# Eight slot one-hot columns per instruction in 16 bits, attention steps written out, the gate's function table loaded early, and the output-weight setup placed behind the first turns

## The chip, the cores and the metric

The kernel runs on one core of one Trainium2 chip. Times are device microseconds (us) of one launch. The runs of the kernel before took 849.07, 849.39 and 851.77 us, median 849.39. A traced execution of the same program took 843.71 us, of which 841.6 us are the span that the trace covers.

Engines are called PE (TensorE; its weight loads are listed apart as PEld), DVE (VectorE), ACT (ScalarE), POOL (GpSimd) and SP (SyncE, which only issues transfers). Each runs its own list of instructions in order, and they meet at semaphores.

## The reference

A small language-model layer on 32 sequences of 128 tokens: a hashed embedding, one block of causal attention with 16 heads, and a mixture of 8 experts of which each token takes two.

```python
def tok(ids, weight, proj):                       # 16384 buckets, rank 64 -> 256
    h1, h2 = (ids * 31 + 7) % 16384, (ids * 131 + 13) % 16384
    return 0.5 * (weight[h1] @ proj + weight[h2] @ proj)

def attn(x, ln_w, ln_b, wq, wk, wv, wo):          # 16 heads of 16, causal, softmax
    y = layernorm(x, ln_w, ln_b)
    q, k, v = y @ wq, y @ wk, y @ wv
    return softmax(q k^T / 4 + causal) v @ wo + x

def ffn(x, router_w, gate_w, up_w, down_w):       # 8 experts, inner width 704
    probs = softmax(x @ router_w.T)
    top_w, top_idx = top_k(probs, 2)
    h = silu(x @ gate_w[e].T) * (x @ up_w[e].T)   # for the two chosen experts e
    return sum over e of top_w[e] * (h @ down_w[e].T)

h = tok(x, weight, proj)
h = h + attn(layernorm(h), ...)
h = h + ffn(layernorm(h), ...)
```

## The kernel before

The work has four stages on one core, and every engine's list is written by hand, engine by engine; there is no scheduler.

**Setup.** SP loads tokens, the projection and the attention weights; DVE builds constants (among them `iota_h`, the numbers 0 to 127 in 16 bits) and hashes; POOL gathers the first embedding rows with indirect transfers. Then the function `setup`, which PE, ACT and DVE each have, folds the layer norm and the router into the weights. On PE it turns the output weights `wo_s` (L677) and the projection, multiplies the folded projections (L684, L687) and biases (L694, L698), multiplies the turned weights with the centred router (L705, six products of two passes each), and computes a constant row from the value bias (L711). `setup` stands inside the first step, ahead of the logits of sequence 0 (L850).

**Attention.** `run_sequences` runs 38 steps. In one step the engines work on up to seven sequences at once, each in another phase: `early` (embedding and projection, L835), `front` (turn, queries and keys, L803, L818), `mid` (scores, L724 and L729, in two halves), `back` (weighted values), `chosen` (output, router) and `past`. PE works at the step's parts in a fixed order, beginning with the scores of `mid` (the first L724 of a step) and ending with L850. DVE takes row maxima (L1222), one scaling of the embedding (L1338) and differences (L1230); the second half of the scores waits for those. Steps 4 to 25 (by the index of `mid`) are a hardware loop of two steps a turn, on every engine; there the targets of the waits are computed in registers. The steps before and after are written out with constant targets:

```python
straight(-3, 4)
with eng.Fori(2, (EARLY + 2) // 2) as k:      # EARLY = 24
    for u in range(2):
        step(*(At(k, u).plus(d) for d in (3, 2, 1, 0, -1, -2, -3)), None)
straight(EARLY + 2, SEQS + 3)
```

**Routing.** Each of the 4096 tokens has two slots in tiles of 128 rows, sorted by expert: 71 tiles. DVE computes the slot of every token and choice (64 columns, `PAIRS`), splits it into row and tile number, and for each column builds two 16-bit one-hots: the row's (L1481, 128 wide) and the tile's times the token's number (L1482, 71 wide). PE multiplies them into a table of tokens by slot (L867, `bank[4]`), one product a column. 32 columns of buffers lie between the two (`RING`). Behind the last column DVE computes a weight scale (`scale_of`, first instruction L1285), waits for the table and reads it (L1488). From it come the indices of the first two tiles (`tok_idx`, L1493, semaphore `tidx`), the list of all tiles (`tok_of`, L1495, semaphore `tok_sb`) and the expert of each tile (`exp_of`, L1505). POOL waits for `tok_sb`, then fetches the first tiles with indirect transfers (L619).

**Tiles.** For each of the 71 tiles PE turns the tokens (L877), multiplies them with the gate and up weights of the tile's expert (L893, two halves) and, a tile later, with the down weights (L917). ACT applies Silu (L1136) between the halves, prepares pieces of the next expert's weights, and copies the next tile's turned tokens out (L1116); DVE forms the product (L1522). PE's first product of the second tile waits for that copy.

The names and lines above are those of the kernel before, as in the rows further down.

## Time and profile before

| | us |
|---|---|
| runs (three) | 849.07, 849.39, 851.77 |
| median | 849.39 |
| the traced execution | 843.71 |
| its span | 841.6 |
| setup until the first scores (first L724) | 0 to 29.4 |
| attention steps until the first routing step on DVE | 29.4 to 370 |
| routing until the first L893 | 370 to 407 |
| tiles | 407 to 841.6 |

The span is the time from the first to the last recorded instruction. The traced execution lies 5.7 us below the median of the runs; durations and times of single instructions come from it. PE is busy for 91% of the span, DVE for 76%, ACT for 66%, POOL for 57%. These shares are means over four stages that have different limits, so each stage is read for itself: who works, who waits, and what ends the last wait. The granted clock of PE has two levels, 1.00 being 2.4 GHz and 0.50 being 1.2 GHz.

### The profile page before, as it was taken

How to read it: one execution, taken by the hardware profiler on the slowest of the kernel's cores; microseconds unless marked ns; L12 is line 12 of the kernel's file. 1: busy time of each engine (PE TensorE's matmuls, PEld its weight loads, DVE VectorE, ACT ScalarE, POOL GpSimd, SP SyncE). 2: the span in 40 equal slices, each digit the busy share in tenths (PEclk: the TensorE clock that was granted, in tenths of full speed). 3: DMA queues.
4: the chain of work that ended last, by engine and by line, in shares of the span. 5: the costliest groups of instructions: out<-in, count | busy, mean ns of one | idle time of the engine just before them, and what ended most of it. 6: DMA issues, size and time to landing. Idle time of an engine off the chain costs nothing. (4 is left out here: it accounts for less than half of the span.)

```text
span 841.6 us, 30729 instructions
## 1 busy us (share of the span) xinstructions
PE 763.6 (91%) x9561; PEld 645.2 (77%) x9562; DVE 643.4 (76%) x2020; ACT 552.1 (66%) x1384; POOL 481.2 (57%) x668
## 2 busy tenths in 40 slices
PE   4899999999999988835599999999999999999995
PEld 2577777777777766512599999999999999999994
DVE  2478888888888889789688897888877665665663
ACT  2377777777777866830578787786878555555552
POOL 5356666666566654430477676777767654554542
PEclk9599999999999999855799999999999999999998
DMA  4605992111111110000023222222223323223232
GB/s 115 178 15 146 273 268 77 33 42 34 31 31 31 34 32 29 27 32 1 23 43 45 49 44 44 39 48 38 49 38 52 50 42 50 44 44 50 41 47 26
DMA packets 48935, 49.19 MB, mean 58 GB/s; under 512 B 14736, under 2 KB 43408, under 8 KB 48880
## 3 DMA queue, kind: packets, MB, share of 16 engines
q0 software_dynamic: 15680, 20.80, 15.3%
q1 hardware_dynamic: 33200, 27.69, 10.9%
q8 instruction: 31, 0.51, 0.3%
q14 instruction: 24, 0.20, 0.1%
HBM read 30.60 MB, written 17.86 MB: 58 GB/s over the span
## 5 line engine op out<-in xcount | busy, mean ns | idle before, releaser
L893 PE MATMUL bank<-region,gu_all 128*128 128x128 f16 x4686 | 276.4, 219 | 7.0 <-DVE region L1522 3.5
L893 PEld LDWEIGHTS bank<-region,gu_all 128*128 x4686 | 266.9, 97 | 14.5 <-issue 10.5
L630 POOL DMA_INDIRECT out_hidden<-region,row_idx x71 | 118.6, 1670 | 74.5 <-DVE region L1552 42.3
L917 PE MATMUL bank<-down_all,region 128*128 x1207 | 143.3, 273 | 3.3 <-DVE region L1534 2.5
L1522 DVE SCALAR_TENSOR_TENSOR region<-bank,tile_gain,region 128x384 f32<-128x384 f32 x142 | 86.6, 616 | 61.3 <-ACT region L1139 47.2
L917 PEld LDWEIGHTS bank<-down_all,region 128*128 128x128 f16 x1207 | 114.8, 98 | 16.8 <-issue 4.5
L1136 ACT ACTIVATE region<-bank,tile_gain 128x384 f32<-128x384 f32 (+1 forms) x142 | 74.7, 526 | 79.0 <-PE bank L893 75.9
L619 POOL DMA_INDIRECT region<-normed_tokens,tok_idx x71 | 71.1, 1002 | 85.5 <-DVE tok_of L1495 32.7
L1222 DVE TENSOR_REDUCE region<-bank 128x4 f32<-128x512 f32 x128 | 85.1, 685 | 23.4 <-PE bank L729 22.2
L543 POOL DMA_INDIRECT region<-in_emb,gathered_idx x64 | 65.1, 1017 | 35.1 <-POOL gathered_idx L540 25.3
L739 PE MATMUL bank<-ident,region 128*128 128x128 f32 x512 | 81.4, 283 | 1.3 <-ACT region L1014 1.3
L965 ACT ACTIVATE region<-bank,region 128x128 f32<-128x128 f32 x256 | 73.7, 383 | 6.5 <-DVE region L1222 6.5
L729 PE MATMUL bank<-region 32*128 32x256 f32 x512 | 74.7, 410 | 0.0
L1014 ACT ACTIVATE region<-bank 128x512 f32<-128x512 f32 x128 | 71.7, 633 | 1.5 <-PE bank L739 1.5
L739 PEld LDWEIGHTS bank<-ident,region 128*128 128x128 f32 x512 | 58.8, 142 | 13.1 <-ACT region L965 1.5
L1552 DVE TENSOR_SCALAR region<-bank,slot_w,tile_gain 128x256 f32<-128x256 f32 x71 | 38.6, 543 | 32.6 <-PE bank L917 27.4
L1152 ACT CAST region<-region 128x384 f16<-128x384 f32 x71 | 36.3, 512 | 37.8 <-PE bank L917 37.0
L729 PEld LDWEIGHTS bank<-region 32*128 32x128 f32 x512 | 44.7, 188 | 18.5 <-issue 15.2
L995 ACT ACTIVATE scaled<-gu_all,weight_scale 128x768 f32 (+1 forms) x32 | 28.0, 876 | 33.6 <-DVE weight_scale L1292 33.6
L552 POOL TENSOR_TENSOR gu_all<-scaled,gu_all 128x768 f32 (+1 forms) x32 | 49.0, 1530 | 2.0 <-ACT gu_all L1005 1.3
L582 POOL TENSOR_TENSOR base<-new_base,value_row 128x264 f32<-128x264 f32 x32 | 23.8, 743 | 41.1 <-DVE hidden L1352 41.1
L1116 ACT COPY region<-bank 128x512 f16<-128x512 f16 x71 | 41.6, 586 | 6.2 <-PE bank L877 4.4
(232 smaller groups left out, 1400.3 us busy)
## 6 DMA issues: line engine op xcount, KB each, us to landing
gu_all<-in_gate_up SPq DMA_DIRECT2D x16, 352.0 KB
normed_tokens<-x_row SPq DMA_DIRECT2D x32, 129.0 KB, 2.1
gu_all<-in_gate_up SPq DMA_DIRECT2D x16, 256.0 KB
down_all<-in_down SPq DMA_DIRECT2D x8, 512.0 KB
out_hidden<-hidden SPq DMA_DIRECT2D x32, 128.0 KB, 1.9
region<-normed_tokens,tok_idx POOLq DMA_INDIRECT x71, 2.8
out_hidden<-region,row_idx POOLq DMA_INDIRECT x71, 3.9
region<-in_emb,gathered_idx POOLq DMA_INDIRECT x64, 2.5
```

Of the source, the lines that this page charges most:

```text
L543: eng.indirect_dma_start(out=pair_emb[:, at.u, c * RANK:(c + 1) * RANK], out_offset=None, in_=emb, in_offset=bass.IndirectOffsetOnAxis(ap= ...
L619: eng.indirect_dma_start(out=xe[:, at.u, :], out_offset=None, in_=xs, in_offset=bass.IndirectOffsetOnAxis(ap=tok_idx[:, at.u:at.u + 1], ax ...
L630: eng.indirect_dma_start(out=out, out_offset=bass.IndirectOffsetOnAxis(ap=row_idx[:, at.u:at.u + 1], axis=0), in_=y_s[:, at.u, :], in_offs ...
L729: mm = eng.matmul(S[q % 2][:, m * 2 * P:(m + 1) * 2 * P], q_t[group, at.u, m, :], k_masked[group, at.u, m * 2 * P:(m + 1) * 2 * P], start= ...
L739: mm = eng.transpose(PT[q % 2][:, h * P:(h + 1) * P], probs[:, q, h * P:(h + 1) * P], ident[:, :])
L893: mm = eng.matmul(out, parts[c][w_part], xe_t[:, at.u, (x_part * KC + c) * P:(x_part * KC + c + 1) * P], start=(c == 0 and x_part + w_part ...
L917: mm = eng.matmul(bank[6][:, 0:D], h_part[:, half, c * P:(c + 1) * P], parts[c][w_part], start=(half == 0 and c == 0 and h_part is h_hi an ...
L965: act = eng.activation(probs[:, q, h * P:(h + 1) * P], S[q % 2][:, h * P:(h + 1) * P], ACT.Exp, bias=minus_max[:, q, h:h + 1])
L1014: eng.activation(probs_t[:, q, :], PT[q % 2][:, :], ACT.Exp if q % 2 else ACT.Copy).then_inc(pT_sb, 1)
L1136: act = eng.activation(silu[:, half, 0:columns], bank[2 * half][:, 0:columns], ACT.Silu, scale=tile_gain[:, at.u, 0:1])
L1222: eng.tensor_reduce(minus_max[:, q, :], S[q % 2][:, :].rearrange("p (h t) -> p h t", h=QH), AX, ALU.max, negate=True).then_inc(max_odd if ...
L1522: eng.scalar_tensor_tensor(out=h_s[:, half, :], in0=bank[2 * half + 1][:, 0:3 * P], scalar=tile_gain[:, at.u, 1:2], in1=silu[:, half, :], ...
```

## The change

Five edits, in the program's order.

- **`iota_h`** holds every number eight times (128x8 elements instead of 128); `token_of` is 16 bits wide.
- **Setup.** The four turns of `wo_s` leave `setup` and stand behind the turn of sequence 0 in the next step (`turn_output_weights`); their products with the router, four of the six, and the constant row stand behind the queries and keys of sequence 0 (`fold_output_weights`). ACT's copies and DVE's copy move with them. The two products of the projection stay in `setup`, and `setup` ends with a wait for them.
- **Attention.** All 38 steps are written out.
- **Routing.** Eight columns at a time, in three `tensor_tensor` instructions with 16-bit inputs and outputs: the tile's one-hot (71x8), the row's one-hot (128x8), the tile's one-hot times the token (71x8). The column is the innermost index, so that PE reads each one-hot with a step of eight elements. PE waits once for eight products. The ring holds four such groups. POOL's first fetches wait for `tidx` alone; the wait for `tok_sb` stands behind them and behind one piece of weights.
- **Silu.** After the last exponential of the attention ACT applies Silu to one column (`silu_table`).

PE's list in the setup, before (from the router mean to the first logits):

```order
L673 MATMUL bank<-rw_s,region 128x8 x2
L677 MATMUL bank<-ident,wo_s 128x128 x4
L680 MATMUL bank<-ident,proj_s 128x128 x2
L684 MATMUL bank<-region,scaled 128x512 x2
L687 MATMUL bank<-region,scaled 128x256 x2
L694 MATMUL bank<-lnb_s,region 32x1 x32
L698 MATMUL bank<-lnb_s,region 128x1 x4
L705 MATMUL bank<-region 128x8 x6
L711 MATMUL bank<-wo_s,region 128x264 x2
L850 MATMUL bank<-proj_r,region 128x8
```

PE's list now, from the last product of `setup` to the projection of sequence 1 (L699 is L705 of before, L707 is L677, L714 and L720 are the rest of L705 and L711, L847 is L835):

```order
L699 MATMUL bank<-region 128x8 x2
L862 MATMUL bank<-proj_r,region 128x8
L806 MATMUL bank<-ident,region 128x128
L811 MATMUL bank<-ident,region 128x128
L707 MATMUL bank<-ident,wo_s 128x128 x4
L828 MATMUL bank<-region,zqk_s 128x128 x4
L714 MATMUL bank<-region 128x8 x4
L720 MATMUL bank<-wo_s,region 128x264 x2
L847 MATMUL bank<-proj_s,region 128x256
```

The turns, four products and the constant row stand behind L862 (the first logits), L811 (the turn of sequence 0) and L828 (queries and keys), and ahead of L847.

PE's list at the head of the attention loop, before (the end of step 3 and the beginning of the loop):

```order
L761 MATMUL bank<-ident,attn 128x128 x2
L850 MATMUL bank<-proj_r,region 128x8
L385 UNCONDITIONAL_BRANCH
L385 ISA
L97 REGISTER_ALU
L724 MATMUL bank<-causal,identb 64x512 x4
L729 MATMUL bank<-region 128x256 x4
L773 REGISTER_ALU
L780 MATMUL bank<-zv_s,region 128x128 x2
L736 ISA
L90 ISA
L739 MATMUL bank<-ident,region 128x128 x4
```

The same place now:

```order
L769 MATMUL bank<-ident,attn 128x128 x2
L862 MATMUL bank<-proj_r,region 128x8
L732 MATMUL bank<-causal,identb 64x512 x4
L737 MATMUL bank<-region 128x256 x4
L788 MATMUL bank<-zv_s,region 128x128 x2
L747 MATMUL bank<-ident,region 128x128 x4
L798 MATMUL bank<-wo_s,region 128x264 x2
L747 MATMUL bank<-ident,region 128x128 x4
```

The branch, the register operations and the waits that stood as instructions of their own (`ISA`) are gone from between the matrix products.

DVE's list at the end of the one-hots, before (the last of 64 columns, then `scale_of`):

```order
L1481 TENSOR_SCALAR region<-iota_h,region 128x128
L1482 TENSOR_SCALAR region<-iota_h,region,token_of 128x71
L1285 TENSOR_REDUCE exponent<-bank 128x2
L1288 TENSOR_SCALAR exponent<-exponent 128x2
L1292 TENSOR_SCALAR weight_scale<-exponent 128x2
```

The same place now (the last of eight groups, then `scale_of`):

```order
L1513 TENSOR_TENSOR region<-iota_h,region 128x568
L1515 TENSOR_TENSOR region<-iota_h,region 128x1024
L1518 TENSOR_TENSOR region<-region,token_of 128x568
L1314 TENSOR_REDUCE exponent<-bank 128x2
L1317 TENSOR_SCALAR exponent<-exponent 128x2
L1321 TENSOR_SCALAR weight_scale<-exponent 128x2
```

128 instructions have become 24, of eight times the elements, in front of the same `scale_of`.

The diff, cut to its core:

```diff
-RING = 32
+GROUP = 8
+RING = 4
...
-        iota_h = sb("iota_h", [P, P], F16)
+        iota_h = sb("iota_h", [P, P, GROUP], F16)
...
-        token_of = sb("token_of", [P, PAIRS])
+        token_of = sb("token_of", [P, PAIRS], F16)
...
-        hi_f, lo_f = part(PAIRS), part(PAIRS)
-        onehot_lo = part(RING, P, dt=F16)
-        onehot_hi = part(RING, TILES + 1, dt=F16)
+        hi_h, lo_h = part(PAIRS, dt=F16), part(PAIRS, dt=F16)
+        onehot_lo = [part(P, GROUP, dt=F16) for _ in range(RING)]
+        onehot_hi = [part(TILES, GROUP, dt=F16) for _ in range(RING)]
+        onehot_token = [part(TILES, GROUP, dt=F16) for _ in range(RING)]
...
-            straight(-3, 4)
-            with eng.Fori(2, (EARLY + 2) // 2) as k:
-                for u in range(2):
-                    step(*(At(k, u).plus(d) for d in (3, 2, 1, 0, -1, -2, -3)), None)
-            straight(EARLY + 2, SEQS + 3)
+            straight(-3, SEQS + 3)
...
-            eng.wait_ge(tok_sb, 1)
...
-                waits_apart(eng, (tok_sb, 1), (tidx, at.i + 1))
+                waits_apart(eng, (hashed, 5), (tidx, at.i + 1))
...
             second_weights(0, early_expert[0], PIECES - 1)
+            eng.wait_ge(tok_sb, 1)
             eng.wait_ge(row_sb, 1)
...
-                for m in range(KC):
-                    for c in range(KC):
-                        mm = eng.transpose(S[0][:, (m * KC + c) * P:(m * KC + c + 1) * P], wo_s[:, c, m * P:(m + 1) * P], ident[:, :])
-                mm.then_inc(r_turned, 1)
...
+                eng.wait_ge(r_flat, 1)
+                for m in range(KC):
+                    mm = eng.matmul(PT[1][:, KC * EXPERTS:(KC + 1) * EXPERTS], proj_t[:, m, :], centred_r[:, m, :], start=(m == 0), stop=(m == KC - 1))
+                mm.then_inc(r_fold, 1)
+                eng.wait_ge(r_put, 1)
+                eng.wait_ge(fold_sb, 4)
+            def turn_output_weights():
+                for m in range(KC):
+                    for c in range(KC):
+                        mm = eng.transpose(S[0][:, (m * KC + c) * P:(m * KC + c + 1) * P], wo_s[:, c, m * P:(m + 1) * P], ident[:, :])
+                mm.then_inc(r_turned, 1)
+            def fold_output_weights():
                 eng.wait_ge(r_flat, 2)
-                for n in range(KC + 1):
+                for n in range(KC):
                     for m in range(KC):
-                        turned_w = wo_t[:, m, n * P:(n + 1) * P] if n < KC else proj_t[:, m, :]
-                        mm = eng.matmul(PT[1][:, n * EXPERTS:(n + 1) * EXPERTS], turned_w, centred_r[:, m, :], start=(m == 0),
-                                        stop=(m == KC - 1))
+                        mm = eng.matmul(PT[1][:, n * EXPERTS:(n + 1) * EXPERTS], wo_t[:, m, n * P:(n + 1) * P], centred_r[:, m, :],
+                                        start=(m == 0), stop=(m == KC - 1))
                 mm.then_inc(r_fold, 1)
                 eng.wait_ge(r_put, 2)
                 eng.wait_ge(value_b, 1)
                 for c in range(KC):
-                    mm = eng.matmul(S[1][:, 0:WIDE], value_bias[:, c, :], wo_s[:, c, :], start=(c == 0), stop=(c == KC - 1))
+                    mm = eng.matmul(OB[:, 0:WIDE], value_bias[:, c, :], wo_s[:, c, :], start=(c == 0), stop=(c == KC - 1))
                 mm.then_inc(row_const, 1)
-                eng.wait_ge(fold_sb, 4)
...
+                    if isinstance(front.i, int) and front.i == 0:
+                        turn_output_weights()
...
+                    if isinstance(front.i, int) and front.i == 0:
+                        fold_output_weights()
...
-            for c in range(PAIRS):
-                eng.wait_ge(oh_lo, c + 1)
-                eng.wait_ge(oh_hi, c + 1)
-                mm = eng.matmul(bank[4][:, (c % 2) * TILES:(c % 2 + 1) * TILES], onehot_lo[:, c % RING, :], onehot_hi[:, c % RING, 0:TILES],
-                                start=(c == 0), stop=(c == PAIRS - 1), skip_group_check=True)
+            for g in range(PAIRS // GROUP):
+                eng.wait_ge(oh_lo, g + 1)
+                eng.wait_ge(oh_token, g + 1)
+                for c in range(GROUP):
+                    n = g * GROUP + c
+                    mm = eng.matmul(bank[4][:, (n % 2) * TILES:(n % 2 + 1) * TILES], onehot_lo[g % RING][:, :, c],
+                                    onehot_token[g % RING][:, :, c], start=(n == 0), stop=(n == PAIRS - 1), skip_group_check=True)
                 mm.then_inc(tab_mm, 1)
...
-                eng.wait_ge(r_turned, 2)
-                eng.copy(wo_t.rearrange("p a b -> p (a b)"), S[0][:, :]).then_inc(r_flat, 1)
+                eng.wait_ge(r_turned, 1)
...
+            def copy_output_weights():
+                eng.wait_ge(r_turned, 2)
+                eng.copy(wo_t.rearrange("p a b -> p (a b)"), S[0][:, :]).then_inc(r_flat, 1)
+            def copy_value_row():
                 eng.wait_ge(row_const, 1)
-                eng.copy(value_row[:, :], S[1][:, 0:WIDE]).then_inc(row_in, 1)
+                eng.copy(value_row[:, :], OB[:, 0:WIDE]).then_inc(row_in, 1)
...
+            eng.wait_ge(c_exp, SEQS)
+            eng.activation(silu_table[:, :], exp_sum, ACT.Silu).then_inc(table_in, 1)
...
-            eng.tensor_copy(iota_h[:, :], count_lo).then_inc(const_v, 1)
+            eng.tensor_copy(iota_h[:, :, :], count_lo.unsqueeze(2).to_broadcast([P, P, GROUP])).then_inc(const_v, 1)
...
+                eng.tensor_copy(proj_r[:, :], PT[1][:, KC * EXPERTS:(KC + 1) * EXPERTS]).then_inc(r_put, 1)
+            def put_output_weights():
+                eng.wait_ge(r_fold, 2)
                 eng.tensor_copy(wo_s[:, :, D:], PT[1][:, 0:KC * EXPERTS].rearrange("p (c n) -> p c n", c=KC)).then_inc(r_put, 1)
-                eng.tensor_copy(proj_r[:, :], PT[1][:, KC * EXPERTS:(KC + 1) * EXPERTS]).then_inc(r_put, 1)
...
+                        put_output_weights()
...
-            done(eng.tensor_copy(hi_f, hi_i))
-            done(eng.scalar_tensor_tensor(out=lo_f, in0=hi_f, scalar=-float(P), in1=pos_f, op0=ALU.mult, op1=ALU.add))
-            for c in range(PAIRS):
-                if c >= RING:
-                    eng.wait_ge(tab_mm, c - RING + 1)
-                eng.tensor_scalar(onehot_lo[:, c % RING, :], iota_h[:, :], lo_f[:, c:c + 1], None, ALU.is_equal).then_inc(oh_lo, 1)
-                eng.tensor_scalar(onehot_hi[:, c % RING, 0:TILES], iota_h[:, 0:TILES], hi_f[:, c:c + 1], token_of[:, c:c + 1], ALU.is_equal,
-                                  ALU.mult).then_inc(oh_hi, 1)
+            done(eng.tensor_copy(hi_h, hi_i))
+            done(eng.scalar_tensor_tensor(out=lo_h, in0=hi_h, scalar=-float(P), in1=pos_f, op0=ALU.mult, op1=ALU.add))
+            for g in range(PAIRS // GROUP):
+                columns = slice(g * GROUP, (g + 1) * GROUP)
+                if g >= RING:
+                    eng.wait_ge(tab_mm, g - RING + 1)
+                eng.tensor_tensor(onehot_hi[g % RING], iota_h[:, 0:TILES, :], hi_h[:, columns].unsqueeze(1).to_broadcast([P, TILES, GROUP]),
+                                  ALU.is_equal).then_inc(oh_hi, 1)
+                eng.tensor_tensor(onehot_lo[g % RING], iota_h[:, :, :], lo_h[:, columns].unsqueeze(1).to_broadcast([P, P, GROUP]),
+                                  ALU.is_equal).then_inc(oh_lo, 1)
+                eng.wait_ge(oh_hi, g + 1)
+                eng.tensor_tensor(onehot_token[g % RING], onehot_hi[g % RING],
+                                  token_of[:, columns].unsqueeze(1).to_broadcast([P, TILES, GROUP]), ALU.mult).then_inc(oh_token, 1)
             scale_of(1, bank[5][:, 0:2 * P])
-            eng.wait_ge(tab_mm, PAIRS)
+            eng.wait_ge(tab_mm, PAIRS // GROUP)
```

## Rows read from the trace of the kernel before

**Rows 1.** Work by stage: us, busy (count) by engine, granted PE clock, DMA share, GB/s.
```profile
25.00:42.00 17.00, 14.23 (x68) 9.47 (x68) 7.35 (x18) 6.76 (x24) 6.73 (x11) 0.50 0.51 144
84.00:126.00 42.00, 41.07 (x453) 30.51 (x452) 36.57 (x120) 32.49 (x102) 26.78 (x53) 1.00 0.95 271
374.24:397.99 23.75, 13.66 (x63) 6.55 (x63) 23.75 (x128) 0.00 (x0) 0.00 (x0) 0.50 0.00 1
440.00:800.00 360.00, 355.97 (x5297) 336.90 (x5295) 268.51 (x769) 249.12 (x504) 230.42 (x220) 1.00 0.28 45
```

**Rows 2.** Timeline of PE in the setup: start us, us, engine line op [idle before <-releaser].
```profile
11.54 0.44 PE L798 MATMUL bank<-ident,region 128*128 128x128 f32 x1 [11.54 <-DMA region<-in_emb,gathered_idx]
...
14.78 1.09 PE L677 MATMUL bank<-ident,wo_s 128*128 128x128 f32 x4
...
21.41 1.48 PE L705 MATMUL bank<-region 128*128 128x8 f32 x12
...
23.23 1.16 PE L711 MATMUL bank<-wo_s,region 128*128 128x264 f32 x4 [0.34 <-DVE proj_r L1214]
...
25.78 1.23 PE L818 MATMUL bank<-region,zqk_s 64*128 64x128 f32 x8 [0.99 <-ACT region L1061]
...
28.06 1.19 PE L835 MATMUL bank<-proj_s,region 128*128 128x256 f32 x2 [1.06 <-DVE region L1313]
```

**Rows 3.** Timeline of PE, beginnings of score halves (L724) in steps 2, 3, 13, 14, 15.
```profile
50.89 0.41 PE L724 MATMUL bank<-causal,identb 64*64 64x512 bf16 x4
...
60.36 0.41 PE L724 MATMUL bank<-causal,identb 64*64 64x512 bf16 x4
...
64.44 0.41 PE L724 MATMUL bank<-causal,identb 64*64 64x512 bf16 x4
...
158.18 0.41 PE L724 MATMUL bank<-causal,identb 64*64 64x512 bf16 x4
...
162.14 0.41 PE L724 MATMUL bank<-causal,identb 64*64 64x512 bf16 x4
...
168.07 0.41 PE L724 MATMUL bank<-causal,identb 64*64 64x512 bf16 x4 [0.36 <-issue]
...
177.72 0.41 PE L724 MATMUL bank<-causal,identb 64*64 64x512 bf16 x4
```

**Rows 4.** Timeline of POOL and DVE in step 3 and of DVE in step 13.
```profile
62.94 0.67 POOL L575 TENSOR_TENSOR x_row<-x,x_row 128x256 f16<-128x256 f32 x1
...
63.07 0.63 DVE L1338 TENSOR_SCALAR region<-region 128x128 f32<-128x128 f32 x1
...
160.99 0.28 DVE L1338 TENSOR_SCALAR region<-region 128x128 f32<-128x128 f32 x1
```

**Rows 5.** Single lines on DVE: count, min/median/max ns, first to last start.
```profile
L1481 DVE TENSOR_SCALAR region<-iota_h,region x64: 247/251/255, 374.2 to 397.6; 128x128 f16<-128x128 f16 x64
...
L1482 DVE TENSOR_SCALAR region<-iota_h,region,token_of x64: 299/302/305, 374.4 to 397.8; 128x71 f16<-128x71 f16 x64
```

**Rows 6.** Timeline of DVE behind the last one-hot.
```profile
397.99 0.42 DVE L1285 TENSOR_REDUCE exponent<-bank 128x2 f32<-128x256 f32 x1
...
399.47 0.23 DVE L1488 COPY region<-bank 128x71 f32<-128x71 f32 x1
```

**Rows 7.** Two-input instructions on DVE by line: shapes, count, busy us, mean ns.
```profile
L1502 DVE TENSOR_TENSOR region<-region 128x568 f32<-128x568 f32 x1 | 0.8, 750 | 0.0
...
L1470 DVE TENSOR_TENSOR region<-region,chosen_mask 128x512 f32<-128x512 f32 x1 | 0.7, 692 | 0.0
```

**Rows 8.** Timeline of the first tile on POOL, ACT and PE.
```profile
401.52 1.29 POOL L619 DMA_INDIRECT region<-normed_tokens,tok_idx  x1 [32.67 <-DVE tok_of L1495]
...
410.98 1.28 ACT L1136 ACT_TABLE_LOAD   x1 [5.05 <-PE bank L893]
...
415.16 0.59 ACT L1116 COPY region<-bank 128x512 f16<-128x512 f16 x1
...
415.91 2.30 PE L893 MATMUL bank<-region,gu_all 128*128 128x128 f16 x38 [3.12 <-DVE region L1522]
```

13 lines of the change are left out of this document (10 added, 3 removed).

## The prediction

> **What bounds the kernel now.** I read the stages first, then in each the wait that ends last. In the tile stage PE is busy for 355.97 of 360 us, the attention at full clock looks the same (41.07 of 42), and the one-hot stretch is the opposite: DVE is busy for all of its 23.75 us while PE waits for it at half clock [rows 1]. So in the tiles and in attention only what shortens PE's own list or its waits counts; in routing what shortens DVE's chain; and because PE is dense from the second tile on, whatever is won ahead of it moves everything behind it. Three places need a closer look: the setup up to the first scores, where PE's list is one chain [rows 2]; the step of the attention [rows 3, 4]; and the way from the last one-hot to the second tile [rows 5 to 8].
>
> **Part 1, the one-hots (the largest term).** Today 64 pairs of a 128-wide and a 71-wide instruction, 251 and 302 ns each, overlapping [rows 5]. From the first at 374.24 to `scale_of` at 397.99 they take 23.75 us [rows 1, 6], 0.371 a pair. The new work is eight groups of 568, 1024 and 568 elements. No row shows a two-input instruction on DVE with 16-bit data alone. The nearest are in 32 bits: 568 elements in 750 ns, 512 in 692 [rows 7]; 58 ns for 56 elements, so 1.04 ns an element and 158 ns fixed.
> - Upper end, one element per 1.04 ns: 750 + 1225 + 750 = 2.72 us a group. Instructions without a wait between them overlap; a pair's 553 ns take 371, about 0.09 an instruction, so 2.47 a group and 19.8 in all. Saving: 4.0 us.
> - Lower end, two elements in that time: 454 + 691 + 454 = 1.60, less 0.26 is 1.34 a group, 10.75 in all. Saving: 13.0 us.
>
> I take the second, by the row nearest in data type: the 128-wide 16-bit instruction lasts 251 ns in all [rows 5]. Less the 158 fixed that is 93 ns for 128 elements, 0.73 each, so 16-bit data do pass at more than one element per 1.04 ns on this engine; that two inputs may do it too is the assumption. The Trainium skill ("VectorE: DVE Perf Modes", the perf-mode tier table) says that `tensor_tensor` on 16-bit operands in SBUF takes two elements a cycle, 1224 ns against 2293 in 32 bits for 2048 elements; by it the saving is the 13.0, and no row here shows it.
>
> PE behind it: eight products follow each group. Weight loads took 6.55 us for 63, 104 ns each, at half clock [rows 1], so a group costs PE about 0.85, less than DVE's 1.34. The last group leaves PE some 1.1 us of work after DVE's last one-hot instead of one product. That is covered by `scale_of`, 397.99 to 399.47, 1.48 us [rows 6], which DVE does before it waits for the table. Were the cover gone, it would cost up to 0.9.
>
> What the rows don't show is PE reading with a step of eight elements (16 bytes) in both operands. The Trainium skill ("SBUF — State Buffer", Door 1, the note on cachelines) speaks against the new layout there: full rate needs two hits in each 16-byte line, and here each element lies in another. I weigh it as a rival below.
>
> **Part 2, attention written out.** The step's length is the distance between its first L724 [rows 3]. In the loop steps 13 and 14 together take 177.72 - 158.18 = 19.54 us: 9.89 for the one that ends in the branch, with 0.36 of idle PE put down to issue, and 9.65 for the other. A step written out today, step 2, takes 60.36 - 50.89 = 9.47. Step 3 is the first with all seven phases, and its second score half begins 4.08 us into the step instead of 3.96 as in step 13 [rows 3]: DVE's L1338 lasts 0.63 us instead of 0.28, since it sits beside POOL's L575, which ends at 63.61 [rows 4]. In step 13 register work on POOL happened to move that collision away. In written-out steps nothing moves it, so I take 9.47 + 0.12 = 9.59, about 9.6. Saving for 22 steps: 11 x (19.54 - 19.2) = 3.8, and 0.1 for entering the loop: 3.9. Bounds: 9.47 gives 11 x 0.60 = 6.6 and with the entry 6.7; a collision that costs what the branch did gives 0. The price is more instruction code to be fetched, some of it in 84 to 126 us, where the transfer engines are 95% busy with expert weights [rows 1]; see the third rival.
>
> **Part 3, setup.** PE's list loses ahead of the first logits: the four turns (1.09 us, the next group began 0.89 later: 0.9), eight of the twelve passes of L705 (8/12 of 1.48: 1.0), and L711 with a DVE copy ahead of it (1.16 and 0.1, its successor began 1.0 later: 1.1). That is 3.0 [rows 2]. All of it comes back before L835. The turns stand in front of L818, where PE idled 0.99 for ACT: cover, 0.1 left over. The eight passes stand behind L818, where PE idled 1.06 for DVE's keys: covered. Then PE waits for DVE's copy (0.2) and does L711 (1.1), with nothing to hide it, and the projection of the next sequence and the first scores queue behind it on PE: 1.3. ACT's 0.59 us copy and the copy of the row fall into its own idle time. Net 3.0 - 1.4 = 1.6. But PE ran at half clock from 25.0 to 42.0 [rows 1], and the moved passes now lie about where that began: at half clock 1.0 + 1.1 us of them double, +2.1. If instead the clock stays up longer, PE's 14.2 busy us there shrink. I take 1.0 gained, bounds 3 gained and 0.6 lost. `iota_h` grows from 128 to 1024 elements, at most 1.0 us more by the 1.04 above, on DVE some 5 us before PE's first product, which waits for a gather until 11.54 [rows 2]: nothing, and 0.5 if it delays POOL's gather.
>
> **Part 4, Silu and the first fetch.** The table load of 1.28 us stands on ACT at 410.98, when the first gate product is ready. Behind it ACT's list runs without a pause to the copy L1116 at 415.16, for which PE's second tile waits until 415.91 [rows 8]. Loaded at about 370, when ACT is idle, it saves 1.28: the second half's product and PE's turn are ready by 412.8, so what is late next is still ACT's list. I take 1.3, bounds 1.3 and 0.5. POOL's first fetch started at 401.52 after `tok_of` [rows 8]; now it waits for an index two short instructions earlier, 0.2; bounds 0 and 0.5.
>
> **Sum.** 13.0 + 3.9 + 1.0 + 1.3 + 0.2 = 19.4 us. The traced execution took 843.7 us (841.6 of span and 2.1 around it) and would take 824.3; the median of the runs, 849.39, lies 5.7 higher, and I carry that over: **830.0 us**.
>
> **Rivals.**
> 1. *DVE takes one element per 1.04 ns.* For: both 32-bit rows [rows 7]; against: the 0.73 ns above. Routing saves 4.0 instead of 13.0: 839.0.
> 2. *PE's stepped reads bind.* If loads and products of the one-hots take twice 104 ns, a group costs PE 1.66 us against DVE's 1.34; the table is ready 1.35 + 8 x 1.66 = 14.6 us after the start plus 0.2, where DVE would read it after 10.75 + 1.48 = 12.2. 2.6 more: 832.6. At four times it is 1.35 + 26.6 = 28.0, and the routing stretch would be 2.7 longer than today's 25.2: 845.3. For: no row with such a step; against: PE waits for DVE in this stretch anyway.
> 3. *Slower: code fetch starves.* 22 steps of about 230 instructions on PE, and the other engines' lists, now stream in while expert weights fill the transfer engines. If each written-out step waits for its code, the gain of 19.4 is gone at 19.4/22 = 0.9 us a step; at 1.1 a step it is 854. Against: step 2 and step 3 are written out today and their whole length is explained without such a wait [rows 3], though the weights were only beginning to load.
> 4. *The unrolling gives nothing*, since the collision of rows 4 or a late code block costs in each step what the branch did: 833.9.
>
> **Chances.** The forecast 0.62 (own range 825 to 832); rival 1 0.12; rival 2 0.12, nearly all of it at twice; rival 3 0.03; rival 4 0.11. Cases of both signs don't share the mass: all but rival 3 and the far end of rival 2 are faster. The range reaches from 824 (attention at 9.47 and setup at 3) to 839.5, so it takes in rivals 1 and 4 and the near end of 2; a little of the tails is left out. About 0.3% (2.5 us) is what a measurement of this kernel can tell from no change. Faster by more than that: 0.95; within it: 0.02; slower: 0.03.
>
> **What the profile of the changed kernel would show.** The 1024-wide instruction at about 0.69 us (1.22 in rival 1); from the first one-hot to `scale_of` about 10.8 us; DVE without idle time there (in rival 2 it waits for PE, whose loads are longer than 104 ns); the first L724 of steps 4 to 25 about 9.6 apart, with the second half 4.1 into the step, and none longer between 84 and 126 us; the first scores about 1 us earlier than 29.4; no table load after the first gate product. Most wrong I would be if the 1024-wide instruction took over 1.2 us, or if steps came out at 9.9 or more.

## The result, and the profile of the changed kernel

| | before | changed |
|---|---|---|
| median of the runs beside each other, us | 849.4 | 830.68 |
| single runs, us | 849.07 to 851.77 | 829.12 to 831.40 |
| traced execution, its span, us | 843.71, 841.6 | 829.12, 827.4 |

The ratio of the times is 0.977, 95% interval 0.975 to 0.979: faster by 18.7 us by the medians, where 19.4 were forecast, and by 14.6 us by the two traced executions. Both differences are real, and the experiments below find out what lies between them.

Work by stage in the changed kernel, with the columns of [rows 1]: stretch, length, busy time and count of PE, PEld, DVE, ACT and POOL, granted clock, DMA share, GB/s.

```profile
21.60:42.00 20.40, 18.94 (x83) 13.77 (x82) 7.74 (x22) 7.73 (x26) 6.69 (x11) 0.50 0.65 177
84.00:126.00 42.00, 40.76 (x434) 29.91 (x438) 36.84 (x120) 32.15 (x101) 26.23 (x52) 1.00 0.96 262
374.24:384.86 10.62, 8.52 (x56) 6.81 (x56) 10.62 (x25) 0.00 (x0) 0.00 (x0) 0.50 0.00 0
430.00:790.00 360.00, 356.05 (x5289) 335.88 (x5287) 266.85 (x761) 248.03 (x502) 230.36 (x219) 1.00 0.28 45
```

DVE is still busy for the whole one-hot stretch, but that lasts 10.62 us instead of 23.75. PE in the tiles is as dense as it was. PE's clock is halved from 21.6 us on, not from 25.0.

The three one-hot lines on DVE (least, median and greatest ns, first to last start), to set beside [rows 5]:

```profile
L1513 DVE TENSOR_TENSOR region<-iota_h,region x8: 449/452/456, 374.2 to 383.5; 128x568 f16<-128x568 f16 x8
L1515 DVE TENSOR_TENSOR region<-iota_h,region x8: 685/690/693, 374.6 to 383.9; 128x1024 f16<-128x1024 f16 x8
L1518 DVE TENSOR_TENSOR region<-region,token_of x8: 450/452/455, 375.2 to 384.5; 128x568 f16<-128x568 f16 x8
```

DVE behind them (start, duration), to set beside [rows 6], and PE's last three products of the one-hots:

```profile
384.86 0.43 DVE L1314 TENSOR_REDUCE exponent<-bank 128x2 f32<-128x256 f32 x1
...
386.15 0.16 DVE L1332 TENSOR_TENSOR gains<-gains,down_gain 128x1 f32<-128x1 f32 x1
386.43 0.23 DVE L1524 COPY region<-bank 128x71 f32<-128x71 f32 x1
...
385.75 0.58 PE L881 MATMUL bank<-region 128*128 128x71 f16 x3
```

From the first one-hot at 374.20 to the read of the table at 386.43 are 12.23 us; before it was 374.24 to 399.47, 25.23. The end of `scale_of` at 386.31 and that of PE's last product at 386.33 come together, so the cover named in the prediction was just long enough.

Two written-out steps, first and second score half (L732), and what stands around the second half, to set beside [rows 3, 4]:

```profile
158.31 0.41 PE L732 MATMUL bank<-causal,identb 64*64 64x512 bf16 x4
162.37 0.41 PE L732 MATMUL bank<-causal,identb 64*64 64x512 bf16 x4
167.88 0.41 PE L732 MATMUL bank<-causal,identb 64*64 64x512 bf16 x4
...
160.87 0.67 POOL L575 TENSOR_TENSOR x_row<-x,x_row 128x256 f16<-128x256 f32 x1
161.01 0.61 DVE L1367 TENSOR_SCALAR region<-region 128x128 f32<-128x128 f32 x1
...
84.62 0.33 PE L806 MATMUL bank<-ident,region 128*128 128x128 f32 x1 [0.73 <-DMA region<-in_emb,gathered_idx]
```

The step takes 9.57 us, its second half begins 4.06 us in, and DVE's instruction lasts 0.61 us beside POOL's, as forecast. The last row is new: in step 5 PE waits 0.73 us for a gather, while the transfer engines are 96% busy with expert weights.

The start of the tiles on ACT, POOL, DVE and PE, to set beside [rows 8]:

```profile
369.68 1.28 ACT L1136 ACT_TABLE_LOAD   x1
...
388.20 1.58 POOL L618 DMA_INDIRECT region<-normed_tokens,tok_idx  x1 [19.39 <-DVE tok_idx L1529]
391.17 1.76 DVE L1541 CAST exp_of<-region 1x71 int32<-1x71 f32 x1
391.22 1.65 POOL L552 TENSOR_TENSOR down_all<-scaled,down_all 128x768 f32 x1
393.94 1.35 PE L907 MATMUL bank<-region,gu_all 128*128 128x128 f16 x11 [1.70 <-issue]
...
401.35 1.85 PE L907 MATMUL bank<-region,gu_all 128*128 128x128 f16 x30 [1.84 <-ACT region L1142]
```

The table is loaded ahead of the routing, and PE waits 1.84 us at the second tile instead of 3.12. The profile puts the end of that wait to DVE's product (L1522) before and to ACT's copy (L1142) now; in both kernels these two end within 0.04 us of each other, and before, the table load on ACT had delayed both. DVE's product before (the copy is in [rows 8]), then both now:

```profile
415.17 0.62 DVE L1522 SCALAR_TENSOR_TENSOR region<-bank,tile_gain,region 128x384 f32<-128x384 f32 x1
```
```profile
400.60 0.59 ACT L1142 COPY region<-bank 128x512 f16<-128x512 f16 x1
400.61 0.62 DVE L1558 SCALAR_TENSOR_TENSOR region<-bank,tile_gain,region 128x384 f32<-128x384 f32 x1
```

### The profile page after: what moved, and what is told of

Same layout as the page of the kernel before. It is cut to its first block and busy times, and to the rows that moved or that the text cites. A ratio compares the mean times of both kernels' runs of the same rounds, so it can differ in the third digit from the quotient of the medians.

```text
span 827.4 us, 29610 instructions
## 1 busy us (share of the span) xinstructions
PE 764.2 (92%) x9561; PEld 648.6 (78%) x9562; DVE 634.1 (77%) x1916; ACT 554.0 (67%) x1385; POOL 481.0 (58%) x668
## 5 line engine op out<-in xcount | busy, mean ns | idle before, releaser
L618 POOL DMA_INDIRECT region<-normed_tokens,tok_idx x71 | 71.3, 1005 | 70.0 <-DVE tok_idx L1529 19.4
L1251 DVE TENSOR_REDUCE region<-bank 128x4 f32<-128x512 f32 x128 | 85.1, 686 | 19.4 <-PE bank L737 17.2
L737 PEld LDWEIGHTS bank<-region 32*128 32x128 f32 x512 | 45.1, 190 | 18.7 <-issue 15.2
L1142 ACT COPY region<-bank 128x512 f16<-128x512 f16 x71 | 41.6, 586 | 6.2 <-PE bank L891 4.5
L559 POOL TENSOR_TENSOR region<-region,minus_half 128x2 f32<-128x2 f32 x32 | 23.4, 730 | 38.0 <-DVE region L1447 38.0
```

Of the source, the lines that this page charges most:

```text
L618: eng.indirect_dma_start(out=xe[:, at.u, :], out_offset=None, in_=xs, in_offset=bass.IndirectOffsetOnAxis(ap=tok_idx[:, at.u:at.u + 1], ax ...
L737: mm = eng.matmul(S[q % 2][:, m * 2 * P:(m + 1) * 2 * P], q_t[group, at.u, m, :], k_masked[group, at.u, m * 2 * P:(m + 1) * 2 * P], start= ...
L1251: eng.tensor_reduce(minus_max[:, q, :], S[q % 2][:, :].rearrange("p (h t) -> p h t", h=QH), AX, ALU.max, negate=True).then_inc(max_odd if ...
```

## Where the time went, by stage

All lengths are taken between the first instructions of stages in the traces of the runs below (us). "First scores" counts from the start of the span. The last column but one is a part of the one before it: the time from PE's 46th turn of tokens (L877 in the kernel before) to its 71st and last.

| trace | first scores | steps 4 to 25 | steps 26 to 30 | first one-hot to table | table to first gate | first gate to end | of it, 46th to 71st turn | span |
|---|---|---|---|---|---|---|---|---|
| before | 29.4 | 214.9 | 56.4 | 25.2 | 7.5 | 434.6 | 144.6 | 841.6 |
| before_again | 31.7 | 214.9 | 58.0 | 25.2 | 7.5 | 434.8 | 144.6 | 845.4 |
| routing_only | 31.8 | 215.0 | 57.9 | 12.2 | 7.5 | 435.1 | 144.6 | 833.2 |
| unroll_only | 31.7 | 211.0 | 56.5 | 25.2 | 7.5 | 438.1 | 146.2 | 843.3 |
| old_setup | 31.6 | 211.3 | 57.9 | 12.2 | 7.5 | 434.5 | 145.7 | 828.4 |
| loop_kept | 30.7 | 215.3 | 58.0 | 12.2 | 7.5 | 434.8 | 145.0 | 832.5 |
| changed | 30.2 | 212.1 | 58.1 | 12.2 | 7.5 | 433.5 | 145.7 | 827.4 |
| after_again | 30.5 | 211.6 | 56.6 | 12.2 | 7.5 | 436.3 | 145.7 | 828.4 |
| columns_outer | 30.6 | 211.3 | 59.5 | 21.1 | 7.5 | 435.3 | 145.7 | 839.5 |
| compare_32bit | 30.8 | 211.2 | 58.0 | 18.9 | 7.5 | 434.6 | 145.7 | 833.0 |
| piece_later | 30.6 | 211.4 | 56.5 | 12.2 | 6.6 | 433.8 | 145.6 | 824.6 |
| pool_order | 30.7 | 209.0 | 57.5 | 12.3 | 7.5 | 434.1 | 145.6 | 824.6 |
| filled | 28.9 | 211.0 | 56.6 | 12.2 | 7.5 | 434.6 | 146.2 | 823.4 |
| combined | 29.2 | 209.5 | 54.5 | 12.2 | 7.5 | 435.4 | 145.7 | 820.8 |

The columns that PE's clock does not decide (one-hots, table to gate) repeat to a tenth, and the steps to 1.1 us among the written-out kernels with POOL's old order. The columns in which PE's clock changes move by up to 2.8 us between executions of one program (first scores and steps 26 to 30 of the kernel before, first gate to end of the changed one).

## Experiments

**The kernel before, once more (before_again).** No edit.

> The kernel before, once more, to see where the 5.7 us lie by which its traced execution (843.7) is shorter than the median of its runs (849.4). Median expected: 849.4, ratio 1.000. Theory A: executions differ in when PE's clock falls and rises (25.0 to 42.0, 335.5 to 339, 352 to 356 and 359.5 to 410.7 us in the first trace); then the new trace has other times for these, and the 22 looped steps (215.0 us from the start of step 4 to that of step 26) and the tiles from 415.9 us on (425.7 us) stay within 0.3. Theory B: the difference lies in the tiles, for instance in late fetches; then the tile stage is longer by up to 5 us and everything up to the second tile stays at 415.9 within 0.5.

Measured: 849.89 us in ten runs, ratio 1.001 (0.998 to 1.005). Theory A. The new trace has the same steps 4 to 25 and the same tiles as the first, a setup that is 2.3 us longer and steps 26 to 30 that are 1.6 us longer. The granted clock just before the first scores, in the first trace of before, in the second and in the changed kernel:

```profile
22.70:24.90 2.20, 1.74 (x10) 1.28 (x9) 0.72 (x5) 0.47 (x3) 0.00 (x0) 1.00 1.01 335
```
```profile
22.70:24.90 2.20, 1.86 (x9) 1.77 (x9) 0.61 (x5) 0.00 (x0) 0.00 (x0) 0.50 1.02 332
```
```profile
21.70:24.90 3.20, 3.00 (x16) 2.50 (x16) 0.63 (x5) 1.55 (x5) 1.20 (x3) 0.50 1.05 318
```

The same instructions on the same program ran at full clock in one execution and at half clock in the other. The first trace of before, on which the prediction rests, was a lucky one. Over the 47 runs of before in these comparisons, 844.2 to 855.7 us, the time goes with the time at half clock, which is 2 x (1 - mean granted clock) x span: 81 us in the fastest (span 842.1, clock 0.952), 102 in the slowest (853.6, 0.940). The fitted slope is 0.45 us per us at half clock, the correlation 0.93; that is a fit, and not an experiment on the clock. So a difference of two single executions is no measure of a change of 3 us here.

**One-hots alone (routing_only).** The changed one-hots, `iota_h`, `token_of` and ring in the kernel before.

> Kernel before with the one-hots alone changed (eight columns an instruction, 16 bits, columns innermost, ring of four). Theory: the stretch from the first one-hot to scale_of shrinks by the 13.1 us that the trace of the changed kernel shows (23.75 to 10.7), and nothing behind it takes that back: 836.3 us. Rival: part of the whole change's 18.7 us by medians, against 14.2 by traces, comes from routing as well (an earlier end of the half clock in the first tile): 832 to 834.

Measured: 833.7 us in four runs, 15.5 less than before; ratio 0.982 (0.977 to 0.986). The stretch is 12.2 us as in the changed kernel: 13.0 saved. The 2.5 by which the medians say more lie in no stage of its trace (span 833.2 against 845.4, 12.2 less). So the theory holds for the stretch, and the time is that of its rival. The runs' clocks can account for it: on average they spend 69.9 us at half clock, 18.5 less than the 88.4 of before. The one-hots run at half clock throughout, so their 13.0 are part of that, and the 5.5 left over are worth 2.5 us at the fitted 0.45. This is an estimate, from four runs that scatter by 3.3 us.

**Unrolling alone (unroll_only) and everything but the unrolling (loop_kept).**

```diff
-            straight(-3, 4)
-            with eng.Fori(2, (EARLY + 2) // 2) as k:
...
-            straight(EARLY + 2, SEQS + 3)
+            straight(-3, SEQS + 3)
```

> Kernel before with the attention steps written out and nothing else. Theory: steps 4 to 26 gain 3 to 4 us, but PE's clock then is halved earlier in the last steps and rises at the same time as before, which takes 2.3 us back by the first one-hot: 848 us. Rival: the loss at the end came from the moved setup, and the unrolling keeps its 3.4 us or more: 846.

> Changed kernel with the hardware loop of steps 4 to 25 put back and everything else as changed. Theory: the unrolling is worth in time what the trace shows from step 4 to step 26 (2.8 to 3.9 us), so this one takes 833.5 to 834.6 where the changed kernel takes 830.7. Rival, from the run in which unrolling alone moved the median by 0.2: what the steps win is given back behind them by the clock, and this one takes 830.7 to 831.

Measured: unroll_only 848.99 us, ratio 1.000 (0.996 to 1.003), in ten runs; loop_kept 837.83, ratio 0.988 (0.984 to 0.991), in four, 3 us above what was expected, where the changed kernel takes 830.8 in ten. By the times, writing the steps out is worth nothing in the one setting and 7 us in the other. By the traces it is worth nearly the same in both, 3.9 and 3.2 us for the 22 steps. What takes it back in unroll_only stands behind the first gate, where the way to the end is 3.4 us longer. One part is the clock. In the trace of unroll_only PE runs the second tile at half clock, where that of before has it at full clock:

```profile
415.20:418.50 3.30, 3.30 (x35) 3.30 (x33) 1.74 (x7) 2.42 (x4) 1.53 (x2) 0.50 0.00 0
```
```profile
416.00:419.40 3.40, 3.40 (x63) 3.40 (x63) 2.26 (x8) 3.35 (x7) 0.42 (x1) 1.00 0.00 0
```

35 products against 63 in about the same time, and the third turn of tokens comes 14.0 us behind the first gate instead of 12.6. Another part, 1.6 us, is in the last tiles, most of which every kernel here runs as a hardware loop of two tiles a turn. From the 46th turn of tokens to the 71st, in before, loop_kept, the changed kernel and unroll_only:

```profile
676.94:821.52 144.58, 144.58 (x2178) 138.13 (x2176) 89.59 (x274) 80.44 (x175) 73.62 (x76) 1.00 0.29 46
666.50:811.49 144.99, 144.99 (x2178) 138.00 (x2176) 89.67 (x274) 80.44 (x175) 73.25 (x75) 1.00 0.29 46
662.17:807.85 145.68, 145.57 (x2178) 137.94 (x2176) 89.70 (x274) 80.44 (x175) 73.13 (x75) 1.00 0.29 45
677.09:823.25 146.16, 145.96 (x2178) 137.88 (x2176) 89.61 (x274) 80.34 (x175) 73.24 (x75) 1.00 0.29 45
```

The same 2178 products at full clock take 144.6 us in before, before_again and routing_only, 145.0 in loop_kept, and 145.6 or more in all ten with written-out steps. So the unrolling costs 0.7 us (changed against loop_kept) to 1.6 (unroll_only against before) in a stage that it does not touch. Every second tile of that loop is longer, by 0.08 us in the changed kernel and 0.13 in unroll_only, and the profile puts PE's idle time there to no other engine. The instruction queues move three or four packets in each of the four stretches, so code that comes late is not seen. The cause is open.

The first expectation named the wrong place: not the last steps took the gain, but the tiles. Over all runs unroll_only spends 92.8 us at half clock on average, before 88.4; loop_kept 79.7, the changed kernel 74.3. With 0.45 us per us of that taken off the mean times, the unrolling is worth an estimated 2.3 and 3.8 us, all stages together. Of the second, 0.7 lies outside the span, which loop_kept's runs exceed by 2.5 us and the changed kernel's by 1.8. Why the clock was against unroll_only in ten runs is open.

**The setup as before (old_setup).** The changed kernel with the turns, folds and constant row ahead of the first logits.

> Changed kernel with the setup of before (turns, folds and the constant row of the output weights ahead of the first logits). Theory: moving them cost, since the clock was halved at 21.3 us instead of 25.0 and the moved passes ran at half clock: the first scores begin at 29.4 again instead of 30.45, and the kernel takes 829.6 us where the changed one takes 830.7, if the last attention steps do not swallow it (then 830.7). Rival, my prediction: the move gains 1.0, so undoing it gives 831.7 and first scores at 31.4.

Measured: 830.46 us in four runs, the same as the changed kernel's 830.8 within its scatter of 829.2 to 835.6. The traces decide, as its clock falls at the same place as that of before_again:

```profile
31.62 0.64 PE L724 MATMUL bank<-causal,identb 64*64 64x512 bf16 x4
...
62.12 0.41 PE L724 MATMUL bank<-causal,identb 64*64 64x512 bf16 x4
```
```profile
30.54 0.64 PE L732 MATMUL bank<-causal,identb 64*64 64x512 bf16 x4
...
61.48 0.41 PE L732 MATMUL bank<-causal,identb 64*64 64x512 bf16 x4
```

The first two rows are old_setup, the others the changed kernel traced once more: the first scores, and the scores at the start of step 3. The four traces whose clock falls early and whose setup is the old one (31.6, 31.7, 31.7, 31.8) are 1.1 us later than the seven with the moved setup and no fillers (30.2 to 30.8, 30.6 in the middle). My theory fell: the move does not cost, and the loss that the first pair of traces seemed to show (29.4 to 30.2) was the clock's. As its rival said, it gains, 1.1 us at the first scores. At the start of step 3 only some 0.7 of it is left (62.1 to 62.7 against 60.0 to 61.6, 62.1 and 61.5 in the middle): in most of these traces the clock comes back at about 43 us with either setup, so scores that start earlier run at half clock for longer. In the median times the gain does not show.

**The layout of the one-hots (columns_outer).** The column becomes the outer index, so that the operand that is spread over the others has step 0 innermost.

```diff
-  iota_h[:, :, :], lo_h[:, columns].unsqueeze(1).to_broadcast([P, P, GROUP])
+  iota_h[:, :, :], lo_h[:, columns].unsqueeze(2).to_broadcast([P, GROUP, P])
-  onehot_lo[g % RING][:, :, c]
+  onehot_lo[g % RING][:, c, :]
```

> Changed kernel with the column as the outer index of the one-hots, so that PE reads each one without a step and the operand that DVE spreads has step 0 in its innermost index. Theory A: DVE's speed needs 16-bit data only, so its 1024-wide instruction stays at 0.69 us; PE's weight loads fall from 145 ns to the 104 of before, and the routing stretch stays at 12.2 us since DVE sets it: 830.7 us. Theory B: the innermost index must move in all operands for DVE to pass two elements at once; then the instruction takes 1.2 us, a group 2.4 and the stretch 20.5: 839.

Measured: 841.2 us, one run, 2.2 above Theory B's time. The 1024-wide line on DVE, then stretches in which eight products of PE start, in this kernel and in the changed one (columns as in [rows 1]):

```profile
L1515 DVE TENSOR_TENSOR region<-iota_h,region x8: 1217/1222/1229, 376.3 to 393.5; 128x1024 f16<-128x1024 f16 x8
```
```profile
378.30:378.70 0.40, 0.40 (x8) 0.40 (x8) 0.40 (x1) 0.00 (x0) 0.00 (x0) 0.50 0.00 0
```
```profile
375.77:376.70 0.93, 0.93 (x8) 0.93 (x8) 0.93 (x3) 0.00 (x0) 0.00 (x0) 0.50 0.00 0
```

Theory B: 1.222 us, what the prediction had worked out for one element per 1.04 ns (1.225). The stretch from the first one-hot to the table takes 21.1 us, 8.9 more. All data have 16 bits here, so the data type alone does not give the speed. The Trainium skill ("VectorE: DVE Perf Modes", Mode 2x_1P) asks for 16-bit data and a step of one, and this agrees. The other rows price what rival 2 feared. They end at the start of the eighth product, so they hold seven distances: 0.38 us without a step and 0.92 with a step of 16 bytes, and between two products in the middle 0.060 and 0.132, 2.2 times. The Trainium skill ("SBUF — State Buffer", Door 1, the note on cachelines) says that each access to a new 16-byte line pays a penalty, and this agrees. But a group of eight costs PE 1.06 us with the step, less than DVE's 1.33, so here it costs nothing.

**One operand in 32 bits (compare_32bit).**

```diff
-        hi_h, lo_h = part(PAIRS, dt=F16), part(PAIRS, dt=F16)
+        hi_h, lo_h = part(PAIRS), part(PAIRS)
```

> Changed kernel in which only the small operand of the two comparisons (hi_h and lo_h, 64 columns) is held in 32 bits; everything else stays in 16. Theory: DVE passes two elements at once only when all operands have 16 bits, so the 1024-wide instruction takes 1.22 us and the 568-wide comparison 0.75, the multiplication stays at 0.45, and the routing stretch grows by 8 x (0.53 + 0.30) = 6.7 us: 837.4 us. Rival: an operand that is spread over the others does not count, the instruction stays at 0.69 and the time at 830.7.

Measured: 834.81 us, one run, where 837.4 was expected; in its trace the stretch takes 18.9 us, 6.6 longer (6.7 expected). The 2.6 that the time is short of lie elsewhere; part is the clock in the setup, which is back at full for 3.4 us from 30.6 on, so that step 3 starts 1.5 us earlier than in the middle of the other traces with this setup. The theory holds to the instruction:

```profile
L1515 DVE TENSOR_TENSOR region<-iota_h,region x8: 1218/1220/1221, 372.7 to 387.8; 128x1024 f16<-128x1024 f16 x8
L1518 DVE TENSOR_TENSOR region<-region,token_of x8: 447/448/451, 373.8 to 389.0; 128x568 f16<-128x568 f16 x8
```

**POOL's order (pool_order).** In each step the two instructions that split the normed tokens (L573, L575) stand ahead of the two that count (L563, L566).

> Changed kernel in which POOL's list does the rounding and the difference of the normed tokens (L573, L575) ahead of the two counting instructions (L563, L566) instead of behind them. Theory: L575 and DVE's L1367 get in each other's way for 0.1 us of each written-out step; half a microsecond earlier L575 is out of the way, L1367 takes 0.3 instead of 0.61 us, the second score half begins 3.96 us into the step instead of 4.07, and some 22 steps win 0.1 each: 828.5 us. Rival: the second half waits for something else (or the collision only moves to another instruction): steps stay at 9.58 and the time at 830.7.

Measured: 828.26 us in four runs, ratio 0.977 (0.974 to 0.980). The steps of its trace (L565 is L575 of the changed kernel):

```profile
156.74 0.41 PE L732 MATMUL bank<-causal,identb 64*64 64x512 bf16 x4
160.69 0.41 PE L732 MATMUL bank<-causal,identb 64*64 64x512 bf16 x4
166.21 0.41 PE L732 MATMUL bank<-causal,identb 64*64 64x512 bf16 x4
```
```profile
158.88 0.67 POOL L565 TENSOR_TENSOR x_row<-x,x_row 128x256 f16<-128x256 f32 x1
159.45 0.28 DVE L1367 TENSOR_SCALAR region<-region 128x128 f32<-128x128 f32 x1
```

9.47 us a step, the second half 3.95 in, DVE's instruction 0.28: the collision was the cause, and it is worth 2.3 us (the 22 steps take 209.0 instead of 211.3, the middle of the seven written-out traces with POOL's old order and no fillers).

**Filling PE's waits (filled).** Products of the identity with itself, which nobody reads.

```diff
+            def filler(out, n):
+                for _ in range(n):
+                    eng.matmul(out, ident[:, :], ident[:, :], start=True, stop=True, skip_group_check=True)
```

> Changed kernel with filler products on PE (identity by identity, 128x128 in 32 bits, 0.21 us each at full clock, read by nobody): 4 and 4 behind the narrow products of the setup, 6, 2 and 8 in the waits of steps 28 to 30, 11 behind the last one-hot product and 3 behind the first turn. Theory: the half clock follows what PE did shortly before, so it is not halved at 332 to 339 (1.6 us), the first tile runs at full clock (1.5 us), and perhaps the half stretch from 21.6 to 42 shrinks (up to 8 us, at 1.7 of filling): 827.6 without the last, down to 821 with it. Rival: the clock falls anyway, and the filling in the setup costs 1.7 to 3.4 us: 832.4 to 834.

Measured: 825.06 us in four runs, ratio 0.972 (0.969 to 0.975), 5.7 less than the changed kernel. The end of the setup, step 30 and the first tile of filled, then step 30 and the first tile of the changed kernel; its setup row stands under before_again:

```profile
21.70:24.90 3.20, 3.15 (x28) 2.91 (x28) 1.10 (x6) 0.72 (x4) 0.34 (x2) 1.00 1.03 318
323.57:335.32 11.75, 11.02 (x114) 8.39 (x114) 11.00 (x36) 7.49 (x24) 3.75 (x8) 1.00 0.08 24
388.86:392.00 3.14, 3.14 (x56) 3.14 (x57) 0.95 (x6) 0.83 (x2) 0.97 (x2) 1.00 0.00 0
```
```profile
325.90:340.67 14.77, 12.30 (x97) 8.58 (x96) 11.16 (x36) 7.90 (x24) 3.74 (x8) 0.77 0.06 19
```
```profile
393.94:397.00 3.06, 3.06 (x29) 3.06 (x30) 0.81 (x6) 0.00 (x0) 0.87 (x1) 0.50 0.00 0
```

All three places run at full clock. Step 30 takes 11.75 us instead of 14.77, the first tile issues 56 products where it issued 29, and the first scores come at 28.9 although two blocks of filling of about 1 us stand ahead of them. The time stays above the 821 hoped for at best. The clock now falls elsewhere, from 32.8 to 39.6 us and from 292.2 to 295.6 in step 27, which takes 12.9 us instead of 11.4. PE waits 1.5 us for DVE there, but it does so in the changed kernel too, at full clock. The runs scatter by 1.2 us.

**Both (combined), and the changed kernel beside it (after_again).** Fillers in steps 27, 31 and 32 were added.

> Both helpers together: POOL's rounding ahead of its counting (steps of 9.47) and filler products in the setup, in steps 27 to 32, behind the one-hots and behind the first turn. Theory: the two act in different places and add up: 825.1 less 2.3 gives 822.8, and the filling of steps 27, 31 and 32 takes 0.5 to 2 more: 821 to 822.5. Rival: the fillers of the added places delay the chain they sit in, or the clock falls elsewhere: 824 to 826.

> The changed kernel once more, beside the next two on the same chip, to see how its executions spread with the clock and to compare like with like. Theory: a median of 830.7 with single runs between 829 and 836; its trace has the loop at 210.9 to 212.1 us and the first scores at 30.2 to 30.7 us. Rival: the loop kept (837.8 in four runs) was that much slower only by chance of the clock, and the changed kernel's own median lies at 833 or above.

Measured: combined 820.7 us, ratio 0.967 (0.964 to 0.970); the changed kernel 831.22, ratio 0.980 (0.977 to 0.982), six runs each. After_again came out as expected, and its rival, a median of 833, fell; combined is 0.3 below what its theory gave. The two helpers add up, and this version beats both kernels: 28.6 us less than before. The clock in 40 slices of the span (tenths of full speed), of before_again, the changed kernel and combined:

```profile
PEclk9599999999999999855699999999999999999999
```
```profile
PEclk9599999999999999865999999999999999999999
```
```profile
PEclk9899999999999999976999999999999999999997
```

**What the first gate waits for (piece_later).** The 7.5 us from the table to the first gate did not move although the fetch was released earlier. Now POOL waits for the expert numbers before the piece:

```diff
+            eng.wait_ge(tile_sb, 1)
             second_weights(0, early_expert[0], PIECES - 1)
```

> Changed kernel in which POOL waits for the experts of the tiles before it splits the last piece of the first expert's weights (L552), so that this no longer runs beside DVE's conversion of the expert numbers (1.76 us). It asks what the first gate product waits for, 7.51 us behind the read of the table in every trace whichever way the fetch is released. Theory: for the expert number, whose conversion is stretched by POOL's instruction; the conversion falls to 0.3 us or less and the first gate product comes 0.5 to 1.4 us earlier, 6.1 to 7.0 us behind the read: 829.5 to 830.2. Rival: for the fetched rows and their copy, in which case the 7.51 us stay and the time is 830.7.

Measured: 826.32 us, one run. With POOL's piece behind it, the conversion of the expert numbers lasts 0.18 us instead of 1.76:

```profile
388.94 0.18 DVE L1542 CAST exp_of<-region 1x71 int32<-1x71 f32 x1
389.30 1.63 POOL L552 TENSOR_TENSOR down_all<-scaled,down_all 128x768 f32 x1 [0.33 <-DVE exp_of L1542]
390.78 3.49 PE L908 MATMUL bank<-region,gu_all 128*128 128x128 f16 x31 [0.78 <-ACT region L1143]
```

The first gate comes 6.58 us behind the table instead of 7.51, and now waits for the copy of the turned tokens. The theory holds in the trace, 0.93 us. The time is 3.2 us below what it forecast, which one run beside one run of before (853.0) can't explain or confirm.

## Why the prediction was right, step by step

- **One-hots, 13.0 forecast: 13.0 measured.** The choice between the two bounds was right: 0.69 us and 0.45 us an instruction, 1.33 us a group (1.34 forecast). Rival 1 is what compare_32bit and columns_outer turn it into. PE's part was mis-sized: a group costs PE 1.06 us and not 0.85, and the 104 ns that I took from [rows 1] were no good base, since without a step products follow each other every 0.06 us (columns_outer) and with it every 0.13. It was covered: PE's last product and `scale_of` end within 0.02 us of each other. Rival 2 had the ratio about right (twice, 2.2 measured) and the base wrong.
- **Attention, 3.9 forecast: 2.8 to 3.9 in seven traces, 3.6 in the middle, and 1.1 lost again in the tiles.** The step of 9.6 and its collision came out as read from step 3, and pool_order shows the cause. Two things were missing in the sum. One is the gather behind the weight loads, which makes step 5 of the changed kernel 0.83 us longer than step 4; the profile lists two such waits in its steps, 1.2 us. The other is the loop of the last tiles, which the prediction put at nothing: 1.1 us longer than before, of which loop_kept has 0.4 without the unrolling.
- **Setup, 1.0 forecast: 1.1 at the first scores, some 0.7 at step 3.** The passes do run at half clock, as the bounds allowed for. But they did in before_again as well, so nothing was lost by that, and that the value came out near is in part luck: neither the 1.6 net of the working nor its 2.1 for the clock was measured.
- **Silu, 1.3 forecast: 1.3.** PE's wait at the second tile fell from 3.12 to 1.84 us. No run has this edit alone, but from the first gate to the third turn of tokens the traces without it and with the second tile at full clock take 12.6 to 12.8 us and the eight with it and no fillers 11.1 to 12.1, 11.5 in the middle. The prediction named ACT's copy alone as what the second tile waits for; the row that it read, in [rows 8], names DVE's product, which ends 0.04 us after the copy and stands behind ACT's Silu as well.
- **Fetch, 0.2 forecast: 0.** This step failed. POOL starts 1.77 us behind the table instead of 2.05, but its instruction takes 1.58 us instead of 1.29 and ends 3.35 us behind it instead of 3.34; and the first gate waits for the expert number anyway (piece_later). Why the issue became longer is open.
- **The 5.7 us carried over.** Right on average, and not by the working: they are the luck of one trace. The sum against like executions is 13.0 + 3.6 + 0.7 + 1.3 - 1.1 = 17.5 us; outside the span the changed kernel's runs spend 1.8 us and those of before 2.1, which makes 17.8. The first medians say 18.7, the means of all runs 18.1 (849.3 in 47, 831.2 in ten). So the 19.4 forecast was somewhat high, by the tiles most of all. The pair of traces alone, 14.2 us of span, would have been a wrong check: 2.3 us are the early fall of the clock in the setup, 1.6 the longer half clock in step 30, and 0.8 the late gathers.
- **Rivals 3 and 4.** In the changed kernel no written-out step shows a wait for code: in steps 4 to 9, under the weight loads, the profile lists PE's waits for gathers alone, and from step 10 to 25 every step takes 9.47 to 9.67 us. Unrolling gives the time in the steps that was read for them, but unroll_only shows that the clock and the tile loop can hide all of it.

## What to carry to other kernels

Where single executions differ by more than a change is worth, compare the lengths of stages in several traces, of those too that the edit does not touch, and look at the granted clock of each stage before putting a difference down to the edit. Group small one-hots so that all three operands of the DVE instruction have 16 bits and step one in the innermost index, and let PE pay for the step as long as it has time. Filling a wait of PE with idle products can win time, where what follows then runs at full clock (step 30: 11.75 us instead of 14.77); and two engines whose instructions stretch each other are told apart by shifting one of them in its own list.

## What was not expected of the hardware

- The same program takes 844 to 856 us, and most of that spread goes with the time at half clock (correlation 0.93): the setup ran at full or half clock in the same place in two executions.
- A loop that the change leaves alone got slower: 25 tiles at full clock take 145.7 us in the kernels with written-out attention and 144.6 in the kernel before.
- Useless products in the setup made the kernel faster: some 2 us of them, at full clock, and the first scores at 28.9 us, where the seven traces with this setup and no fillers have 30.2 to 30.8.
- One operand of 64 columns in 32 bits, or one with step 0 innermost, nearly halves DVE's speed on 1024 elements: 1220 and 1222 ns against 690.
- A conversion of 71 numbers on one partition takes 1.76 us beside a POOL instruction of 1.65 us and 0.18 alone. L1367 takes 0.61 and 0.28 us in the same way. The Trainium skill ("Advanced Engine Details and Errata", VectorE Performance Modes) says that DVE's second port is shared with GpSimd, so that GpSimd's instructions and those of DVE that use both ports block each other. The times agree; that these two instructions use both ports is shown by no run here.
